# First attention's prologue without values: each batch's values in a step of the rounds, single score steps, reordered loads, zeros through the array first

### What does this kernel compute?

```python
q1, k1 = heads(x @ q1_w.T), heads(x @ k1_w.T)      # (4, 16, 256, 16)
q2, k2 = heads(x @ q2_w.T), heads(x @ k2_w.T)
v = heads(x @ v_w.T)
attn1 = softmax(einsum('bhqd,bhkd->bhqk', q1, k1) / 4)
attn2 = softmax(einsum('bhqd,bhkd->bhqk', q2, k2) / 4)
out = einsum('bhqk,bhkd->bhqd', attn1 - lam * attn2, v)
x = layernorm(x + out.reshape(B, S, D) @ o_w.T)
# then, with quant_dequant over blocks of 128:
x = layernorm(x + einsum('emk,enk->emn', quant_dequant_act(x), quant_dequant_weight(ctx)))
```

### What was edited?

The values of batch b are made in step 0, 5, 9 or 13 of the rounds, through bank 3, and copied by ScalarE there. Score steps 0 to 3 run one by one and no longer in interleaved pairs. The second half of the first projection goes to bank 7, and VectorE makes the first keys. The cast of the identity stands first on ScalarE, the maxima of the context (`amax_w_dve`) stand behind `row_max(3)` and `row_max(4)`, and their scales are made in step 0. The weights of group 1 are loaded ahead of the value weights. TensorE first multiplies two 128 x 512 blocks of zeros into bank 3.

```diff
--- before.py
+++ after.py
@@ -437,13 +437,11 @@
             dve.wait_ge(q, base + 3)
             dve.scalar_tensor_tensor(out, e, -ROUND, v, ALU.mult, ALU.add).then_inc(q, 1)
 
-        def amax_w_dve(dve):
-
-            dve.memset(neghalf[:, :], -0.5).then_inc(S["k_neg"], 1)
+        def amax_w_dve(dve, i):
+
             dve.wait_ge(S["ld_ctok"], 32)
-            for i in range(2):
-                dve.tensor_reduce(amw[:, 8 * i:8 * i + 8], ctxtok[i].rearrange("p (a n) -> p a n", a=8),
-                                  AX.X, ALU.max, apply_absolute_value=True).then_inc(S["q_am"], 1)
+            dve.tensor_reduce(amw[:, 8 * i:8 * i + 8], ctxtok[i].rearrange("p (a n) -> p a n", a=8),
+                              AX.X, ALU.max, apply_absolute_value=True).then_inc(S["q_am"], 1)
 
         def scale_w_dve(dve):
 
@@ -510,24 +508,38 @@
 
                 b, g = r // NGRP, r % NGRP
                 if r == 0:
-                    pe.wait_ge(S["ld_x"], 48)
+                    pe.wait_ge(S["ld_x"], 64)
+                elif r == 1:
+                    pe.wait_ge(S["ld_A"], 48)
                 else:
                     pe.wait_ge(S["ld_wqk"], 32)
                 if r >= 2 and w == 1:
                     pe.wait_ge(S["a_qk"], 2 * r + 1)
                 if r == 1 and w == 0:
                     pe.wait_ge(S["a_qk"], 2)
+                out = bank[7][:, 0:SEQ] if r == 0 and w == 1 else bank[6][:, w * SEQ:(w + 1) * SEQ]
                 for k in range(KD):
-                    ins = pe.matmul(bank[6][:, w * SEQ:(w + 1) * SEQ], wqk[:, g, k, w, :],
+                    ins = pe.matmul(out, wqk[:, g, k, w, :],
                                     xT[:, k, b * SEQ:(b + 1) * SEQ], start=(k == 0), stop=(k == KD - 1))
                 ins.then_inc(S["a_pj"], 1)
 
-            def values(b, i):
-
+            def warm():
+
+                pe.wait_ge(S["a_init"], 1)
+                for i in range(2):
+                    pe.matmul(bank[3][:, :], rope_t[:, 1536:1664], rope_t[:, 1536:2048], start=True, stop=True)
+
+            def values(b):
+
+                pe.wait_ge(S["a_mx"], 8)
+                if b >= 1:
+                    pe.wait_ge(S["a_vs"], b)
+                if b == BATCH - 1:
+                    pe.wait_ge(S["q_ts"], 2)
                 for t in range(2):
-                    tt = 2 * (2 * i + b) + t
+                    tt = 2 * b + t
                     for k in range(KD):
-                        ins = pe.matmul(bank[4 + b][:, t * D:(t + 1) * D], xT[:, k, tt * P:(tt + 1) * P],
+                        ins = pe.matmul(bank[3][:, t * D:(t + 1) * D], xT[:, k, tt * P:(tt + 1) * P],
                                         wvA[:, k, :], start=(k == 0), stop=(k == KD - 1))
                 ins.then_inc(S["a_v"], 1)
 
@@ -578,36 +590,26 @@
                                     et(r, kt)[:, j * 512:(j + 1) * 512], start=(kt == 0), stop=(kt == 1))
                 ins.then_inc(S["a_o"], 1)
 
-            def scores(n):
-
-                for i in (n, n + 1):
-                    score_wait(i)
+            def score_alone(n):
+
+                score_wait(n)
                 for w in range(2):
                     for jj in range(2):
-                        for i in (n, n + 1):
-                            ins = score_mm(i, jj, w)
-                ins.then_inc(S["a_s"], 4)
-
+                        ins = score_mm(n, jj, w)
+                ins.then_inc(S["a_s"], 2)
+
+            warm()
             project(0, 0)
             project(0, 1)
-            pe.wait_ge(S["ld_A"], 48)
-            values(0, 0)
-            scores(0)
+            score_alone(0)
+            score_alone(1)
             project(1, 0)
             project(1, 1)
-            values(1, 0)
-            scores(2)
-            pe.wait_ge(S["a_vs"], 2)
-            values(0, 1)
-            values(1, 1)
-            score_wait(4)
-            for w in range(2):
-                for jj in range(2):
-                    ins = score_mm(4, jj, w)
-            ins.then_inc(S["a_s"], 2)
-            pe.wait_ge(S["a_init"], 2)
-            pe.wait_ge(S["a_vs"], 4)
+            score_alone(2)
+            score_alone(3)
             shift_turn(0)
+            score_alone(4)
+            pe.wait_ge(S["ld_wqk"], 32)
 
             for t in range(STEPS):
                 r, k = t // 4, t % 4
@@ -631,8 +633,13 @@
                 if k == 3:
                     if r + 1 < ROUNDS:
                         shift_turn(r + 1)
+                    if r % NGRP == 0:
+                        pe.wait_ge(S["a_vs"], r // NGRP + 1)
                     output(r, 0)
+                if t in (0, 5, 9, 13):
+                    values(t // 4)
                 if t in (10, 20):
+                    pe.wait_ge(S["a_vs"], 3 if t == 10 else 4)
                     quant_w_pe(pe, t // 10 - 1)
                 for b in range(BATCH - 1):
                     u = t - first_step(b)
@@ -665,7 +672,7 @@
         def attn0_act(act):
             def queries(r):
 
-                act.wait_ge(S["a_pj"], 2 * r + 1 if r >= 2 else 2 * r + 2)
+                act.wait_ge(S["a_pj"], 2 * r + 1 if r != 1 else 4)
                 for w in range(2):
                     ins = act.mul(QM[r % 3][:, w, :], bank[6][:, 0:SEQ], rowsel[:, w:w + 1])
                 ins.then_inc(S["a_qk"], 1)
@@ -678,12 +685,11 @@
                                          scale=rowsel[:, 2 + w:3 + w], bias=rowsel[:, 3 - w:4 - w])
                 ins.then_inc(S["a_qk"], 1)
 
-            def values(b, i):
-
-                act.wait_ge(S["a_v"], 2 * i + b + 1)
-                tt = 2 * (2 * i + b)
-                act.copy(VO[:, tt:tt + 2, :, 0:HD0],
-                         bank[4 + b].rearrange("p (a h n) -> p a h n", a=2, h=HEADS)).then_inc(S["a_vs"], 1)
+            def values(b):
+
+                act.wait_ge(S["a_v"], b + 1)
+                act.copy(VO[:, 2 * b:2 * b + 2, :, 0:HD0], bank[3].rearrange(
+                    "p (a h n) -> p a h n", a=2, h=HEADS)).then_inc(S["a_vs"], 1)
 
             def out_evac(r):
 
@@ -692,16 +698,12 @@
                     act.wait_ge(S["a_c"], 4 * r - 3)
                 act.copy(osb, bank[7]).then_inc(S["a_os"], 1)
 
-            act.wait_ge(S["ld_x"], 48)
+            act.wait_ge(S["ld_x"], 64)
+            act.copy(identb[:, :], ident[:, :]).then_inc(S["k_identb"], 1)
             queries(0)
-            keys(0)
-            values(0, 0)
             queries(1)
             keys(1)
-            values(1, 0)
-            values(0, 1)
-            values(1, 1)
-            act.copy(identb[:, :], ident[:, :]).then_inc(S["k_identb"], 1)
+            act.wait_ge(S["a_init"], 2)
             for t in range(STEPS):
                 r, k = t // 4, t % 4
                 kt, pair = k // 2, k % 2
@@ -793,15 +797,21 @@
                     o0 = g // 2 * TOK + b * SEQ
                     dve.transpose(oT[:, o0:o0 + SEQ], rope_t[:, 1280:1536]).then_inc(S["a_ot"], 1)
 
+            dve.wait_ge(S["ld_x"], 64)
+            dve.wait_ge(S["a_pj"], 2)
+            for w in range(2):
+                ins = dve.tensor_scalar(KM[0][:, w, :], bank[7][:, 0:SEQ], rowsel[:, 2 + w:3 + w], rowsel[:, 3 - w:4 - w],
+                                        ALU.mult, ALU.add)
+            ins.then_inc(S["a_qk"], 1)
             dve.wait_ge(S["a_init"], 1)
             for n in range(LEAD - 1):
                 row_max(n)
-                if n == 1:
-                    scale_w_dve(dve)
+            amax_w_dve(dve, 0)
             augment(0)
             dve.wait_ge(S["ld_A"], 48)
             dve.tensor_scalar(neglam[:, :], neglam[:, :], -1.0, None, ALU.mult).then_inc(S["k_neg"], 1)
             row_max(LEAD - 1)
+            amax_w_dve(dve, 1)
             for t in range(STEPS):
                 r, k = t // 4, t % 4
                 if t + LEAD < STEPS:
@@ -816,6 +826,8 @@
                     heads(r - 2)
                 if t in (17, 19):
                     bound_h_dve(dve, t // 2 - 8)
+                if t == 0:
+                    scale_w_dve(dve)
                 if t in (1, 4, 8, 12):
                     quant_w_dve(dve, t // 4, 0)
                 if t in (2, 6, 10, 14):
@@ -1924,12 +1936,14 @@
         def _(sp):
             sp.dma_start(xT[:, :, 0:SEQ], t["xT"][:, :, 0:SEQ]).then_inc(S["ld_x"], 16)
             sp.dma_start(wqk[:, 0, :, :, :], t["wqk"][:, 0, :, :, :]).then_inc(S["ld_x"], 16)
-            sp.dma_start(rowsel[:, :], t["rowsel"]).then_inc(S["ld_x"], 16)
-            for dst, name in ((wvA, "wvA"), (ident, "ident"), (neglam, "neglam")):
+            for dst, name in ((rowsel, "rowsel"), (ident, "ident")):
+                sp.dma_start(dst[:], t[name]).then_inc(S["ld_x"], 16)
+            sp.dma_start(wqk[:, 1, :, :, :], t["wqk"][:, 1, :, :, :]).then_inc(S["ld_A"], 16)
+            for dst, name in ((wvA, "wvA"), (neglam, "neglam")):
                 sp.dma_start(dst[:], t[name]).then_inc(S["ld_A"], 16)
             for i in range(2):
```

(4 more changed lines are left out.)

### Where does the old version spend its time?

How to read it: one execution, slowest core, us unless ns; L and a number is a source line. 1 busy time by engine, 2 the same in 40 slices (tenths; PEclk the granted TensorE clock), 3 DMA queues, 4 the chain that set the end, 5 groups by cost and what they waited for, 6 DMA issues and landing times.

```text
span 887.3 us, 14766 instructions
## 1 busy us (share of the span) xinstructions
PE 836.5 (94%) x4944; PEld 559.8 (63%) x4944; DVE 573.5 (65%) x1941; ACT 420.9 (47%) x1049; POOL 154.5 (17%) x206
## 2 busy tenths in 40 slices
PE   6789888898899999999999999998999999999996
PEld 5445545453375777777777778885666666874553
DVE  3798888887774554455444453236888888356775
ACT  2566566656633444444444442014787778132221
POOL 1000212102558300000000000111444342110001
PEclk9999999999999999999999999999999999999997
DMA  9600000000030010000001000002000000000000
GB/s 284 258 1 2 1 1 1 1 2 25 0 132 18 20 35 18 18 27 27 18 18 35 18 0 1 1 1 118 2 1 0 0 0 0 1 1 0 13 13 24
DMA packets 9182, 25.18 MB, mean 28 GB/s; under 512 B 1872, under 2 KB 4560, under 8 KB 8496
## 3 DMA queue, kind: packets, MB, share of 16 engines
q1 hardware_dynamic: 9136, 24.57, 8.1%
HBM read 23.52 MB, written 1.05 MB: 28 GB/s over the span
## 4 chain that ended last, share of the span: by engine, by line
PE 75%; DVE 18%; issue 3%; ACT 2%; DMA 1%; SPq 0%; POOL 0%; DVEq 0%; POOLq 0%; ACTq 0%
PE bank L1272 12%; PE bank L1756 8%; PE bank L1278 6%; PE bank L1322 6%; DVE rope_t L756 5%; PE bank L1498 5%; PE bank L547 4%; PE bank L1571 3%; PE bank L1555 3%; PE bank L1310 3%; PE bank L1564 3%; PE bank L1296 3%; PE bank L1485 2%; PE bank L1302 2%; PE bank L1311 2%
## 5 line engine op out<-in xcount | busy, mean ns | idle before, releaser
L1272 PE MATMUL bank<-xT,wD 128*128 128x512 f32 x256 | 120.1, 593 | 1.1 <-ACT att L1369 1.1
L756 DVE TENSOR_REDUCE rope_t<-bank 128x2 f32<-128x512 f32 x128 | 83.2, 684 | 23.5 <-PE bank L539 23.5
L713 ACT ACTIVATE att<-bank 128x1024 f32<-128x1024 f32 x64 | 65.5, 1024 | 60.4 <-PE bank L547 60.4
L1436 DVE COPY big<-bank 128x256 f32 (+1 forms) x64 | 27.2, 424 | 103.4 <-PE bank L1311 103.2
L1376 ACT ACTIVATE E<-E,nmax 128x128 f32<-128x128 f32 (+1 forms) x128 | 57.1, 447 | 77.5 <-DVE nmax L1419 77.5
L297 POOL TENSOR_SCALAR vareps<-mv 128x1 f32<-128x1 f32 x32 | 8.8, 273 | 435.5 <-DVE mv L277 346.7
L1756 PE MATMUL bank<-big,xT 128*128 128x512 f32 x160 | 72.6, 596 | 0.0
L1272 PEld LDWEIGHTS bank<-xT,wD 128*128 128x128 f32 x256 | 46.2, 190 | 34.4 <-issue 31.6
L1392 ACT COPY PT<-bank 128x384 f32<-128x384 f32 x64 | 30.5, 477 | 78.2 <-PE bank L1302 78.2
L1498 PE MATMUL bank<-keys,att 128*128 128x256 f32 x256 | 66.0, 380 | 0.0
L547 PE MATMUL bank<-E,PT 32*128 32x256 f32 x352 | 50.1, 398 | 14.7 <-DVE rope_t L756 8.7
(11 more groups left out here) (248 smaller groups left out, 1848.3 us busy)
## 6 DMA issues: line engine op xcount, KB each, us to landing
wD<-in_wD SPq DMA_DIRECT2D x16, 384.0 KB, 3.0
big<-in_wF SPq DMA_DIRECT2D x1, 2560.0 KB, 9.5
big<-in_woE SPq DMA_DIRECT2D x1, 2048.0 KB, 17.8
woD<-in_woD SPq DMA_DIRECT2D x1, 2048.0 KB, 8.6
woD<-in_ctxtok SPq DMA_DIRECT2D x2, 512.0 KB, 6.0
big<-in_ctxT SPq DMA_DIRECT2D x1, 1024.0 KB, 10.1
xtok<-in_xtok SPq DMA_DIRECT2D x1, 1024.0 KB, 17.8
out<-xtok SPq DMA_DIRECT2D x8, 128.0 KB, 1.7
```

Of the source, the lines that this page charges most:

```text
L713: act.activation(et(r, kt)[:, pair * 1024:(pair + 1) * 1024], bank2[2][:, :], ACT.Exp).then_inc(S["a_ex"], 1)
L756: dve.tensor_reduce(mpad[r % 2][qt].rearrange("p (i d) -> p i d", d=HD0)[:, 2 * m:2 * m + 2, 0], bank[s_bank(n, jj)].rearrange("p (i n) -> ...
L1272: ins = pe.matmul(bk[:, :], wD[par][:, c % 2, k, :], xT[:, k, (c // 2) * 512:(c // 2) * 512 + 512], start=(k == 0), stop=(k == KD - 1))
```

### How fast was the old version?

| what | us |
|---|---|
| time, median of 3 runs (lowest to highest) | 889.38 (888.54 to 892.16) |
| the profiled execution, its own time | 889.08 |
| its span in the trace | 887.3 |
| PE (TensorE matmul) busy, share of the span | 836.5 (94%) |
| DVE (VectorE) busy | 573.5 (65%) |
| ACT (ScalarE) busy | 420.9 (47%) |
| POOL (GpSimd) busy | 154.5 (17%) |

### What happened to the run time?

The edit hardly moved the run time (-0.26%).

The changed kernel takes 887.31 us (median of 20 runs, 886.21 to 890.17) against 889.67 us (20 runs, 888.54 to 892.16). The ratio is 0.9974, with a 95% interval of 0.9967 to 0.9981: 0.26% faster, some 2.4 us. A second comparison, of 12 runs on the chip of the first experiments, gave 888.43 against 890.02 us, 0.9985 [0.9974, 0.9997].

What follows compares the result with a forecast made beforehand. It took the prologue as bound by a chain of hand-overs and early rounds by nearly full TensorE and VectorE. Gain 2 to 3.4 us against loss 3.5 to 4 gave 0 to 2 us slower; predicted 889.8 us, range 886.5 to 893.0.

Steps and rivals of the forecast that it cites:

- Step 0 at 23.2 us if the array is fast from the first projection, at 24.5 if not, and so a gain of 2 to 3.4 us: Prologue: scores, projections, copies and maxima laid end to end start step 0 earlier, a gain of 2 to 3.4 us.
- Two score steps alone lose 1.1 us, twice: Prologue scores on TensorE: 1.13 us for 8 matmuls alone against 1.15 for 16 interleaved, so about 1.1 us lost, twice.
- The zeros as an uncertain 1.5 us: First projections on TensorE: an array warmed by zeros may be fast, giving up to 1.5 us, or again take 3.78 us.
- The best case of 884.5 us: Values hide wholly under VectorE and the warmed array gives its full 1.5 us; faster by over 0.5% had chance 0.08.
- The values given back: 1.9 us in step 0, 1.7 in step 5, 0.4 in steps 9 and 13, with 3.5 to 4 us in all: Rounds: value blocks of 1.9 us each cost time unless TensorE idled there; total loss about 3.5 to 4 us.
- No fall of the clock: Before and in step 0: the sum held no term for a falling clock, only slow first projections of 3.78 us.

Runs made afterwards that it cites:

- the first experiments: The changed kernel unaltered, without the zeros, with the values back in the prologue, and with first keys on ScalarE and late cast: 888.43, 890.27, 885.73, 890.16 us.

### Why was the prediction wrong, and what the time is made of?

The forecast was no change that counts, with a sum of 0 to 2 us to the slower side (889.8 us, range 886.5 to 893.0). The kernel became 2.4 us faster (0.26%). The time lies in the range and within the half per cent, but the direction was wrong.

**Main cause.** Zeros through TensorE ahead of the first projections, and a shorter hand-over from these to the first scores, each pay about 1.8 us. Moving the values into the rounds pays nothing as built: it costs 2.7 us, because it makes TensorE pause before step 0, and the clock then falls.

- Zeros through the array: without them the kernel took 890.27 us, with them 888.43 us on the same chip.
- First keys on VectorE and the table load at 0.73 us instead of behind the first projection: with both undone the kernel took 890.16 us, against the same 888.43.
- Values moved into steps 0, 5, 9 and 13: with all four blocks back in the prologue and all else as changed, it took 885.73 us, 2.7 us less than 888.43.
- Values moved, and the pauses of TensorE before step 0 filled with matmuls that nobody reads: 0.9943 [0.9926, 0.9960] of the kernel before on its chip, clear of the changed kernel's 0.9974 and 0.9985, and no worse than the 0.9954 [0.9938, 0.9970] with the values back. Once the clock holds, the move costs nothing that these runs resolve.

The kernel before took 890.02 us on the chip of the first three of these. With the zeros or the shorter hand-over undone, the ratio to it is 1.0006 and 1.0002: taking away either takes the gain with it. Their intervals, [0.9994, 1.0017] and [0.9991, 1.0013], just overlap with the [0.9974, 0.9997] of the changed kernel beside them, so both sizes are uncertain; the interval with the values back, [0.9938, 0.9970], is clear of it, though not quite of the [0.9967, 0.9981] of the 20 runs.

**Where the rest of the gain went.** The clock is the granted clock of TensorE, and the ruler is the start of a step's Exp on ScalarE. Step 0's Exp starts 3.8 us earlier than before in one trace of the changed kernel and 6.3 us earlier in another, and at step 63 they stand at +1.36 and -1.19 us. In both, the granted clock fell from 1.00 to 0.50 near 18 us, after TensorE had waited 1.18 us for the first keys and 1.72 us for row maxima, and stayed there until about 25 to 27 us. Step 0's projection then took 2.08 us instead of 1.13, its values 2.9 instead of 1.89. With matmuls that nobody reads in the pauses, and the values still in the rounds, the clock stayed at 1.00 and step 63 came 3.88 us earlier than in the trace with equally slow first projections. Of these, 0.16 us were there before the clock fell, so the fall cost about 3.7 us. The mean clocks of the runs point the same way: on the first chip their median was 0.996 for the kernel before, 0.995 with the values back and 0.991 for the changed kernel; on the second it was 0.993 for the kernel before and 0.995 with the pauses filled. A difference of 0.004 over 885 us is an estimated 7.1 us more at half speed (0.004 x 885 / 0.5), and the two traces of the changed kernel have 10.2 and 6.8 us of it ahead of 28 us. The means also hold falls elsewhere, near 218 us and in the last 12 us, that the kernel before has too. The Trainium skill, page "TensorE: Matmul & The Clock Gate", section "What's actually happening", says "the default state is throttled, and activity releases the throttle"; these traces agree, with 8 projections in 3.78 us where no work stood ahead of them and 1.99 us later.

Step by step:

- *Step 0 at 23.2 us if the array is fast from the first projection, at 24.5 if not, and so a gain of 2 to 3.4 us.* Wrong, and too late by 3.9 and 2.7 us. Step 0's matmuls started at 19.28 us with fast projections and at 21.81 us with slow ones, against 26.58 us before: 7.3 and 4.8 us gained. The failed step: the sum had score steps 2 and 3 wait for the copies of round 1, to 16.4 us. They belong to round 0 and wait only for row maxima; they started at 12.89 us, right behind the projections of round 1.
- *Two score steps alone lose 1.1 us, twice.* Wrong for the first pair: steps 0 and 1, written one after the other, took 1.16 us for 16 matmuls, as interleaved ones did. The second pair took 2.00 us, 0.85 us more.
- *The zeros as an uncertain 1.5 us.* The size was near for the first projections (3.78 against 1.99 us, 1.79), and the sum left it as an either-or. It is one from run to run: the same program had 3.78 us in one trace and 1.99 in the next. Taking the zeros out cost 1.84 us at the median. The best case of 884.5 us counts them twice: the gain of 3.4 us had the fast array in it already, and without the second 1.5 us it is 886.0.
- *The values given back: 1.9 us in step 0, 1.7 in step 5, 0.4 in steps 9 and 13, with 3.5 to 4 us in all.* Right in mechanism. At full clock they cost 1.48, 1.48 and 0.23 us (from the trace with filled pauses), 3.2 us in all.
- *No fall of the clock.* The second failed step is this missing term, 3.7 us in the pair of traces above. The sum took the low clock only as a matter of the first projections, and did not ask what TensorE does once its filler work is gone.

From the start of step 0 to step 63 the changed kernel lost 6.1 us in both traces, where the sum had 3.5 to 4; the trace with filled pauses lost 3.3 over the same stretch, nearly all of it for the values, so some 2.8 us go to the low clock. Gain and loss were both put too low, by 3.9 or 2.7 us and by over 2 us. They nearly cancelled, so it was luck that the time came out within 2.5 us of the forecast, and the gain, which was the larger miss, turned the sign.

What stays open: whether the table load or the split of the first copies makes more of the 1.7 us, and how much a third block of zeros adds (0.9961 [0.9947, 0.9976] overlaps with the changed kernel). The zeros and the hand-over were priced only in a kernel whose clock fell before step 0. With the values back the kernel is 4.3 us faster than before (885.73 against 890.02), of which these two would make 3.6 if their prices carry over; the other parts (single score steps, order of loads, later maxima of the context) were not run alone.

### What carries over to other kernels?

Work of TensorE that seems to stand in the way of a chain of hand-overs can be what holds its clock up. Before moving it, sum up how long TensorE will wait without it, and look at the granted clock right behind those waits; here keeping real work (the values) in the pauses, or filling them with work that nobody reads, was 2.7 us or more cheaper than running step 0 at half speed. Read which round a step belongs to before letting it wait for that round's copies, and put a first ScalarE operation without a TensorE operand at the head of its program, so that its table load runs while the loads still land (here at 0.73 us in place of 7.78 or 10.10).

### What was not expected of the hardware?

- The first projections of one program took 1.99 us in some executions and 3.78 us in others, behind zeros that ended 1.77 and 1.44 us earlier. With zeros that ended 0.17 us ahead the traced execution took 1.99 us. The Trainium skill's page "TensorE: Matmul & The Clock Gate", section "What's actually happening", says of the warm-up that it is run-variable; the two traces of the changed kernel agree.
- The clock can fall without any long stop: in the changed kernel's first trace the waits between 10 and 18 us were 1.18 and 1.72 us, and it fell all the same, to 0.50 from 18 us on. With these waits filled down to 0.31 and 0.23 us it did not.
- Multiplying zeros raised the clock in some executions: in the second trace of the changed kernel, after the zeros and 1.77 us of pause, the first projections took 1.99 us, as at the 2.4 GHz level later on; without the zeros they took 3.78 us.
- Two score steps on different row groups, issued one after the other, ran as densely as interleaved ones (1.16 us for 16 matmuls, against 1.15).
